# Scores of four sets in one batch instead of two, a fourth relu buffer, and the tower's large weights loaded late into freed room

## The chip, the cores and the metric

The kernel runs on one core of a Trainium2 chip. The metric is the device time of one execution in microseconds (us). Engines are called as in the profile: PE (TensorE, its weight loads PEld), ACT (ScalarE), DVE (VectorE), POOL (GpSimd), SP (the queue that issues plain DMAs). fp32 matmuls run as two recorded instructions each; fp32r ones as one.

## The reference

1024 samples, 33 embedding fields of 128 numbers each. For each sample all 528 pairs of fields are multiplied element by element, sent through an attention layer, scored against the sample's gnn vector, weighted by the softmax of the scores and summed; then a three-layer tower follows.

```python
e = stack([tbl_f[ids[:, f]] for f in range(33)], axis=1)
inner = e[:, row] * e[:, col]                          # 1024 x 528 x 128
fm = relu(einsum('bpd,ad->bpa', inner, attn_W) + attn_b)
scores = einsum('ba,bpa->bp', gnn_feature, fm)
attn = softmax(scores, axis=1)
attn_output = einsum('bp,bpd->bd', attn, inner) * 100.0
h = concatenate([gnn_feature, attn_output, gnn_feature], axis=1)
h = maximum(h @ W_top1 + b_top1, 0.0)                  # 384 -> 512
h = maximum(h @ W_top2 + b_top2, 0.0)                  # 512 -> 256
y = h @ W_top3
```

## The kernel before

Four samples make a set, four sets a block, eight blocks (32 sets) a tile: 256 sets, 64 blocks, 8 tiles. One loop over e = 0, 2, 4, ... 254 stands on each engine, written out in its own fixed order; semaphores tie them together. For set s:

- DVE multiplies the pairs, 128 x 2112 values of x (`product`, L401). x has a ring of three sets, so `product(s)` waits for the first half of set s-3 on PE.
- Most of x is split in two parts for exact fp32r matmuls. ACT writes `high` = -x (`make_high`, L554; 1056 columns for odd s, 1408 for even), DVE the rest of high (`end_high`, L408) and the first 1056 columns of low (`remainder`, L415). The other 704 columns of low are made by DMA: SP copies x into low (`copy_end`, L255), POOL issues a DMA that adds high to it (`end_remainder`, L327).
- PE does half A of the set (`main_a`): one plain chunk of 352 columns (L684, two instructions) and two chunks of three passes each (L674, L675, L676); then half B (`main_b`): three chunks of three passes. The second and third chunk of B need the DMA's part.
- ACT applies relu to each half (`relu`, L546), 128 x 1056 values from three PSUM banks into fm, a ring of three sets.
- PE scores the set (`score`, L726): 16 instructions on four 32-column parts of the array, accumulated in two more banks over a tile. Everything else PE does uses the array as 128 columns.

The six main banks are two slots of three. The turns A(s), B(s) and the side turn S(m) take the two slots alternately (`turns`, `slot`), and a turn waits for the emptying of the turn two before it (`free_slot`). In a run of halves without a side turn, A(s) thus waits for relu A(s-1), and B(s) for relu B(s-1).

The side turn stands in each block's first iteration, after A(e) (e divisible by 4). PE transposes the next block's gathered embeddings (L756) and does the weighted sum of the block ten before (`final`, L742, from block 10 on). ACT copies the transposes into `fields` (`copy_side`, L565, L566, L570); DVE multiplies and sums the finals (`side_sums`). At a tile's first block DVE takes the maximum of the scores (L444), ACT the exponentials (L587, ahead of relu B(e)) and one normalization (L595, ahead of relu B(e+1)); at e+2 ACT does three more normalizations between relu A and `make_high`, and DVE turns the result (L460).

PE's iteration before is: A(e), the side turn if e is divisible by 4, scores of sets e-2 and e-1, B(e), A(e+1), B(e+1). ACT's is:

```python
if e > 0: relu("B", e - 1)
if e + 1 >= WHOLE: make_high(e + 1)
relu("A", e)                       # then copy_side, if any
if 0 < e < SETS - 2: make_high(e + 2)
relu("B", e)                       # exponentials stand ahead of it at t == 0
relu("A", e + 1)
```

The tower's weights (L271 to L275: w1 768 KB, w2 512 KB, three small ones) are loaded by SP after the copies of sets 2 to 7; DVE adds and scales w1 at e = 8 (L506, L507). After set 255 come two side turns, the last scores, the last softmax, and the tower interleaved with the last tile's weighted sums.

Of the kernel before, what the change touches and what calls it, by code (L numbers as in the profile page):

```python
# [7 lines left out]
HIDDEN1, HIDDEN2 = 512, 256  # L8


def dlrm_tower_kernel(nc, gnn_t, ids_cols, table_base, table, w_top1, b_top1, w_top2, b_top2, w_top3, attn_w_t,
# [13 lines left out]
    P = 128  # L25
# [4 lines left out]
    BSETS = 4  # L30
# [10 lines left out]
    PLAIN = CHUNK  # L41
    SPLIT = 2 * HALF - PLAIN
    BY_DVE = SPLIT - 2 * CHUNK
    X_RING, SPLIT_RING, FM_RING = 3, 3, 3
    FIELD_RING, EMB_RING, EMB_SEMS = 12, 13, 4
    WHOLE = 2
    WARM_UP, WARM_BETWEEN = 16, 4
# [5 lines left out]
    LANE = (BATCH - P) // GROUPS  # L53
    DIAG_RING, DIAG_PART = 4 * BSETS, 2 * BSETS
    DIAG_PARTS = TSETS // DIAG_PART

    with ExitStack() as ctx:
        def sb(name, shape, dt=fp32):
            return ctx.enter_context(nc.sbuf_tensor(name, shape, dt))
# [26 lines left out]
        minus_w_high = sb("minus_w_high", [P, GNN], fp32r)  # L86
        minus_w_low = sb("minus_w_low", [P, GNN], fp32r)
        attn_bias = sb("attn_bias", [P, 1])
        w1 = sb("w1", [P, 3, HIDDEN1])
        w2 = sb("w2", [P, HIDDEN1 // P, HIDDEN2])  # L90
        w3 = sb("w3", [P, HIDDEN2 // P])
        b1 = sb("b1", [P, HIDDEN1 // P])
        b2 = sb("b2", [P, HIDDEN2 // P])
# [1 line left out]
        total = sb("total", [P, 2])  # L95
        result = sb("result", [P, LANE])
        last_result = sb("last_result", [1, P])

        x_flat = x[:, :, :].rearrange("p s n -> p (s n)")
        h1 = x_flat[:, 0:4 * BATCH].rearrange("p (m b) -> p m b", m=4)  # L100
# [92 lines left out]
        def side_within(s):  # L193
            return 0 if s == 2 else (s // BSETS if s % BSETS == 0 and s > 0 else None)
# [38 lines left out]
        def block_landed(eng, n):  # L233

            uses = len([k for k in range(1, n + 1) if k % EMB_SEMS == n % EMB_SEMS])
            eng.wait_ge(gathered[n % EMB_SEMS], 16 * BSETS * uses)
# [3 lines left out]
        @block.sync  # L240
        def _(sp):
            sp.dma_start(ids_raw, ids_cols).then_inc(index_loaded, 16)
            sp.dma_start(attn_w[:, :], attn_w_t).then_inc(consts_loaded, 16)
            sp.dma_start(attn_bias[:, :], attn_b).then_inc(consts_loaded, 16)

            for v in range(BSETS):
                sp.wait_ge(first_gathered[v], 16)
            sp.dma_start(gnn[:, :], gnn_t).then_inc(gnn_loaded, 16)

            def copy_end(s):  # L250

                sp.wait_ge(product_ready, formed(s))
                if s >= SPLIT_RING + WHOLE:
                    sp.wait_ge(main_done, 2 * (s - SPLIT_RING) + 2)
                sp.dma_start(low[:, s % SPLIT_RING, BY_DVE:SPLIT].bitcast(fp32),  # L255
                             x[:, s % X_RING, PLAIN + BY_DVE:2 * HALF]).then_inc(end_copied[s % SPLIT_RING], 16)

            def fill_diag(T, part):

                sp.wait_ge(weights_turned, T + 1)  # L260
                wait(sp, final_filled, TBLOCKS * T + 2 * (part - 1))
                for g in range(GROUPS):
                    q, at = slice(TSETS * g, TSETS * (g + 1)), DIAG_PART * (part % 2)
                    sp.dma_start(diag[q, at:at + DIAG_PART, g, :],
                                 normed_t[q, DIAG_PART * part:DIAG_PART * (part + 1), :]).then_inc(
                                     diag_filled[part % 2], 16)

            for s in range(WHOLE, 2 * BSETS):
                copy_end(s)
            block_landed(sp, 1)  # L270
            sp.dma_start(w1[:, :, :], w_top1.rearrange("(k p) n -> p k n", p=P)).then_inc(tower_loaded, 16)  # L271
            sp.dma_start(w2[:, :, :], w_top2.rearrange("(k p) n -> p k n", p=P)).then_inc(tower_loaded, 16)
            sp.dma_start(w3[:, :], w_top3).then_inc(tower_loaded, 16)
            sp.dma_start(b1[:, :], b_top1).then_inc(tower_loaded, 16)
            sp.dma_start(b2[:, :], b_top2).then_inc(tower_loaded, 16)  # L275
            for s in range(2 * BSETS, SETS):
                copy_end(s)
                T, t = s // TSETS - 1, s % TSETS
                if T >= 0 and t == 6:
                    fill_diag(T, 0)  # L280
                elif T >= 0 and t > DIAG_PART and t % DIAG_PART == 1:
                    fill_diag(T, t // DIAG_PART)
            flat = out.rearrange("b o -> o b")
            sp.wait_ge(layer_copied, TOWER_JOBS.index(lanes[0]) + 1)
            for g in range(GROUPS):
                sp.dma_start(flat[:, LANE * g:LANE * (g + 1)], result[TSETS * g:TSETS * g + 1, :]).then_inc(stored, 16)
            sp.wait_ge(layer_copied, len(TOWER_JOBS))
            sp.dma_start(flat[:, BATCH - P:BATCH], last_result[:, :]).then_inc(stored, 16)
            sp.wait_ge(stored, 16 * (GROUPS + 1))
# [77 lines left out]
        def _(dve):  # L367
# [112 lines left out]
            for e in range(0, SETS, 2):  # L480
                T, t = e // TSETS, e % TSETS
                if e + 2 < SETS:
                    product(e + 2)
                    end_high(e + 2)
                if e > 2:
                    remainder(e + 1)
                m = side_within(e)
                if m is not None:
                    side_sums(m)
                if t == 0 and T >= 1:  # L490
                    softmax_max(T - 1)
                if e + 3 < SETS:
                    product(e + 3)
                if e + 2 < SETS:
                    remainder(e + 2)
                if e + 3 < SETS:
                    end_high(e + 3)
                if e == 0:
                    remainder(3)
                if t == 0 and T >= 1:  # L500
                    softmax_scale(T - 1)
                if t == 2 and T >= 1:
                    softmax_turn(T - 1)
                if e == 2 * BSETS:
                    dve.wait_ge(tower_loaded, 80)
                    nc.vector.tensor_tensor(w1[:, 0, :], w1[:, 0, :], w1[:, 2, :], ALU.add).then_inc(w1_summed, 1)  # L506
                    nc.vector.tensor_scalar(w1[:, 1, :], w1[:, 1, :], 100.0, None, ALU.mult).then_inc(w1_summed, 1)  # L507
            T = TILES - 1
            side_sums(BLOCKS)
            side_sums(BLOCKS + 1)  # L510
            softmax_max(T)
# [12 lines left out]
        def _(act):  # L524
# [92 lines left out]
            for e in range(0, SETS, 2):  # L617
                T, t = e // TSETS, e % TSETS
                if e > 0:
                    relu("B", e - 1)  # L620
                if e + 1 >= WHOLE:
                    make_high(e + 1)
                relu("A", e)
                if e == 0:
                    copy_first(BSETS - 1)
                m = side_within(e)
                if m is not None:
                    copy_side(m)
                if t == 2 and T >= 1:
                    for part in (1, 2, 3):  # L630
                        normalize(T - 1, part)
                if 0 < e < SETS - 2:
                    make_high(e + 2)
                if t == 0 and T >= 1:
                    exponentials(T - 1)
                relu("B", e)
                relu("A", e + 1)
                if e == 0:
                    make_high(2)
                if t == 0 and T >= 1:  # L640
                    normalize(T - 1, 0)
            relu("B", SETS - 1)
            exponentials(TILES - 1)
            for part in range(NORM_OPS):
                normalize(TILES - 1, part)
            act.wait_ge(tower_loaded, 80)
            for job in range(len(TOWER_JOBS)):
                tower(job)
                if job in TOWER_DIAG:
# [5 lines left out]
        def _(pe):  # L655
# [126 lines left out]
            for e in range(0, SETS, 2):  # L782
                main_a(e)
                if e == 0:
                    transpose_first(2)
                    transpose_first(3)
                m = side_within(e)
                if m is not None:
                    side(m)
                if e > 0:  # L790
                    score(e - 2)
                    score(e - 1)
                main_b(e)
                main_a(e + 1)
                main_b(e + 1)
            side(BLOCKS)
            side(BLOCKS + 1)
            score(SETS - 2)
            score(SETS - 1)

            def tower(job):
                cols, layer, m = TOWER_JOBS[job]
                if layer == 0:
                    terms = [(w1[:, 0, m * P:(m + 1) * P], gnn[:, cols]), (w1[:, 1, m * P:(m + 1) * P], attn_out[:, cols])]
                elif layer == 1:
                    terms = [(w2[:, k, m * P:(m + 1) * P], h1[:, k, cols]) for k in range(HIDDEN1 // P)]
                else:
                    terms = [(w3[:, k:k + 1], h2[:, k, cols]) for k in range(HIDDEN2 // P)]
# [16 lines left out]
                last.then_inc(layer_filled, 1)  # L825

            T = TILES - 1
            pe.wait_ge(tower_loaded, 80)
            pe.wait_ge(w1_summed, 2)
            pe.wait_ge(relu_done, 2 * SETS)  # L830
            pe.wait_ge(final_summed, TBLOCKS * T)
# [60 lines left out]
```

## Time and profile before

| | us |
|---|---|
| median of 3 runs | 1219.27 |
| lowest, highest | 1218.19, 1221.98 |
| profiled execution | 1218.4 |
| its span, first to last instruction | 1216.6 |
| mean granted TensorE clock | 0.999 of full speed |
| DMA | mean 171 GB/s, 16 engines about 75% busy |

The time of the profiled execution is 1.8 us more than its span. Busy time of an engine is an average over the span; whether an engine sets the pace is read from the idle time and from the chain of waits, which goes back from the last instruction to whatever released each one.

### The profile page before, as it was taken

What the parts mean: (1) busy time and instruction counts of PE and PEld (TensorE: products, weight loads), DVE (VectorE), ACT (ScalarE), POOL (GpSimd) and SP (SyncE); (2) the same over time, 40 slices, a digit from 0 to 9 for tenths busy, and PEclk for the clock granted to TensorE, in tenths of its full rate; (3) what the DMA queues carried; (4) which work ended last, traced back from release to release, by engine and by line L of the source; (5) the groups of instructions that cost most, each with busy time, mean ns of one, the idle gap of its engine ahead of it and who ended that gap; (6) DMA issues with size and microseconds to landing.
All of it is one profiled execution on the core that took longest, in us unless ns stands there. A gap on an engine that the chain in (4) does not pass through costs nothing.

```text
span 1216.6 us, 24644 instructions
## 1 busy us (share of the span) xinstructions
PE 1192.4 (98%) x9378; PEld 947.7 (78%) x9378; DVE 1104.2 (91%) x944; ACT 949.4 (78%) x1049; POOL 755.6 (62%) x654
## 2 busy tenths in 40 slices
PE   8899999999999999999999999999999999999999
PEld 6677877787777787788778787787877787787866
DVE  6789999999999999999999999999999999999953
ACT  4678887878877888878888778778788778878763
POOL 8677868657676656855667556767667556566200
PEclk9999999999999999999999999999999999999999
DMA  3777778777677777777778777777777777677720
GB/s 105 204 186 186 183 184 189 182 174 184 161 187 182 180 174 172 187 172 187 174 173 190 178 185 170 179 180 189 172 172 189 178 177 180 164 186 184 166 69 1
DMA packets 114270, 207.86 MB, mean 171 GB/s; under 512 B 43621, under 2 KB 44394, under 8 KB 114154
## 3 DMA queue, kind: packets, MB, share of 16 engines
q0 software_dynamic: 45024, 108.89, 47.2%
q1 hardware_dynamic: 68986, 97.41, 23.3%
q8 instruction: 75, 1.23, 0.4%
q14 instruction: 41, 0.34, 0.1%
q10 hardware_dynamic: 144, 0.00, 0.0%
HBM read 19.34 MB, written 0.00 MB: 16 GB/s over the span
## 4 chain that ended last, share of the span: by engine, by line
PE 66%; DMA 10%; DVE 7%; POOL 7%; issue 4%; ACT 3%; SPq 1%; DVEq 0%; POOLq 0%; ACTq 0%
PE scores_psum L726 14%; PE main_psum L674 13%; PE main_psum L676 11%; PE main_psum L675 11%; PE main_psum L684 9%; DMA low<-high 6%; DMA low<-x 5%; DVE x L401 4%; POOL emb L295 4%; PE main_psum L742 3%; PE main_psum L823 2%; PE main_psum L756 2%; POOL low L327 1%; ACT fm L546 1%; DVE normed_t L460 1%
## 5 line engine op out<-in xcount | busy, mean ns | idle before, releaser
L546 ACT ACTIVATE fm<-main_psum,attn_bias 128x1056 f32<-128x1056 f32 x512 | 582.8, 1140 | 223.3 <-PE main_psum L676 221.4
L401 DVE TENSOR_TENSOR x<-fields 128x2112 f32<-128x2112 f32 (+1 forms) x257 | 601.3, 2341 | 3.5 <-ACT fields L570 1.4
L674 PE MATMUL main_psum<-high,minus_w_high 128*128 128x352 f32 x1270 | 496.9, 391 | 19.2 <-DMA low<-high 12.4
L295 POOL DMA_INDIRECT emb<-table,index x256 | 445.7, 1741 | 68.1 <-issue 55.0
L327 POOL DMA_DIRECT2D low<-high x254 | 240.6, 947 | 339.1 <-DMA low<-x 214.4
L676 PE MATMUL main_psum<-low,attn_w_high 128*128 128x352 f32 x1270 | 412.2, 325 | 0.0
L675 PE MATMUL main_psum<-high,minus_w_low 128*128 128x352 f32 x1270 | 411.7, 324 | 0.0
L415 DVE TENSOR_TENSOR low<-x,high 128x1056 fp32r<-128x1056 f32 x254 | 318.5, 1254 | 52.7 <-ACT high L554 49.4
L674 PEld LDWEIGHTS main_psum<-high,minus_w_high 128*128 128x128 f32 x1270 | 239.4, 188 | 114.4 <-ACT fm L546 32.4
L554 ACT ACTIVATE high<-x 128x1408 fp32r<-128x1408 f32 x254 | 312.3, 1230 | 2.4 <-DVE x L401 2.4
L675 PEld LDWEIGHTS main_psum<-high,minus_w_low 128*128 128x128 f32 x1270 | 239.5, 189 | 26.6 <-issue 0.2
L726 PE MATMUL scores_psum<-fm,gnn_col 128*32 128x264 f32 x4096 | 254.4, 389 | 0.0
L676 PEld LDWEIGHTS main_psum<-low,attn_w_high 128*128 128x128 f32 x1270 | 239.1, 188 | 0.0
L684 PE MATMUL main_psum<-x,attn_w 128*128 128x352 f32 x520 | 204.6, 476 | 0.3 <-DVE x L401 0.2
L726 PEld LDWEIGHTS scores_psum<-fm,gnn_col 128*32 128x32 f32 x4096 | 120.0, 109 | 93.6 <-issue 15.7
L408 DVE TENSOR_SCALAR high<-x 128x352 fp32r<-128x352 f32 x254 | 112.7, 444 | 14.5 <-PE main_psum L676 1.4
L684 PEld LDWEIGHTS main_psum<-x,attn_w 128*128 128x128 f32 x520 | 87.0, 189 | 12.6 <-ACT fm L546 0.4
L318 POOL COPY gnn_col<-gnn 128x16 f32<-128x16 f32 x64 | 71.1, 1110 | 0.0
L742 PE MATMUL main_psum<-diag,emb 128*128 128x132 f32 x480 | 64.1, 277 | 0.2 <-ACT fm L546 0.2
L742 PEld LDWEIGHTS main_psum<-diag,emb 128*128 128x128 f32 x480 | 59.0, 190 | 2.0 <-issue 1.5
L423 DVE TENSOR_TENSOR weighted<-main_psum,fields 128x528 f32<-128x528 f32 x60 | 42.1, 701 | 17.9 <-PE main_psum L742 17.8
L428 DVE TENSOR_REDUCE attn_out<-weighted 128x16 f32<-128x528 f32 x64 | 45.0, 703 | 2.2
(69 smaller groups left out, 360.8 us busy)
## 6 DMA issues: line engine op xcount, KB each, us to landing
low<-x SPq DMA_DIRECT2D x254, 352.0 KB
low<-high POOLq DMA_DIRECT2D x254, 352.0 KB
emb<-table,index POOLq DMA_INDIRECT x256, 4.0
diag<-normed_t SPq DMA_DIRECT2D x112, 33.0 KB
w<-w_top SPq DMA_DIRECT2D x1, 768.0 KB, 7.6
gnn<-gnn_t SPq DMA_DIRECT2D x1, 512.0 KB, 3.9
w<-w_top SPq DMA_DIRECT2D x1, 512.0 KB, 8.1
weighted<-ids_cols SPq DMA_DIRECT2D x1, 132.0 KB, 2.3
```

The lines of the kernel that those rows point to most:

```text
L295: nc.gpsimd.indirect_dma_start(out=emb[:, n % EMB_RING, v, :], out_offset=None, in_=table, in_offset=bass.IndirectOffsetOnAxis(ap=index[:, ...
L327: nc.gpsimd.dma_start(out=low[:, s % SPLIT_RING, BY_DVE:SPLIT].bitcast(fp32), in_=high[:, s % SPLIT_RING, BY_DVE:SPLIT].bitcast(fp32), acc ...
L401: nc.vector.tensor_tensor(to.rearrange("p (g k i) -> p g k i", g=rows, k=SHIFTS), left, right, ALU.mult).then_inc(product_ready, 1)
L415: nc.vector.tensor_tensor(low[:, s % SPLIT_RING, 0:BY_DVE], x[:, s % X_RING, PLAIN:PLAIN + BY_DVE], high[:, s % SPLIT_RING, 0:BY_DVE].bitc ...
L546: nc.scalar.activation(fm[:, s % FM_RING, HALF * part:HALF * (part + 1)].rearrange("p (c n) -> p c n", c=3), main_psum[:, at:at + 3, 0:CHU ...
L554: nc.scalar.activation(high[:, s % SPLIT_RING, 0:by_act(s)], x[:, s % X_RING, PLAIN:PLAIN + by_act(s)], ACT.Copy, scale=-1.0).then_inc(hig ...
L674: nc.tensor.matmul(to, minus_w_high[:, :], h, start=True, stop=False)
L675: nc.tensor.matmul(to, minus_w_low[:, :], h, start=False, stop=False)
L676: return nc.tensor.matmul(to, attn_w_high[:, :], l, start=False, stop=True)
L684: last = nc.tensor.matmul(main_psum[:, at + c, 0:CHUNK], attn_w[:, :], x[:, s % X_RING, CHUNK * c:CHUNK * (c + 1)], start=True, stop=True)
L726: last = nc.tensor.matmul(scores_psum[TSETS * g:TSETS * (g + 1), c, 0:BANKED], gnn_col[:, n % 2, v, g, :], fm[:, s % FM_RING, cols], start ...
L742: last = nc.tensor.matmul(banks[:, v // 2, at:at + MOVING], emb[:, n % EMB_RING, v, :], diag[:, t % DIAG_RING, :, :].rearrange("p g i -> p ...
```

## The change

- `FM_RING` goes from 3 to 4. `relu("A", s)` waits for `scored >= s - FM_RING + 1`, so now for the score of set s-4 instead of s-3.
- PE scores four sets at once in each block's first iteration, after the side turn, and none at e+2; the last four sets are scored after the last two side turns.
- On ACT the copies of the transposes move ahead of `relu("A", e)`, except in the first block.
- w1 and w2 lose their own room. w1 is loaded into three places of the embedding ring, w2 into two of the `fields` ring, when the last tile has freed them; all tower loads stand on SP behind the last `copy_end`. DVE waits for all seven before it adds and scales w1, ahead of the last two side sums.

```diff
-    X_RING, SPLIT_RING, FM_RING = 3, 3, 3
+    X_RING, SPLIT_RING, FM_RING = 3, 3, 4
+    TOWER_PARTS = 7
...
-        w1 = sb("w1", [P, 3, HIDDEN1])
-        w2 = sb("w2", [P, HIDDEN1 // P, HIDDEN2])
+        w1_home = [(BLOCKS - FINAL_LAG - 3 + k) % EMB_RING for k in range(3)]
+        w2_home = (BLOCKS - FINAL_LAG - 2) % FIELD_RING
+        w1 = [emb[:, place, :, :].rearrange("p m n -> p (m n)") for place in w1_home]
...
-            block_landed(sp, 1)
-            sp.dma_start(w1[:, :, :], ...)      # and w2, w3, b1, b2
+            for to, source in ((w3, w_top3), (b1, b_top1), (b2, b_top2)):
+                sp.dma_start(to[:, :], source).then_inc(tower_loaded, 16)
+            for k in range(3):
+                sp.wait_ge(final_filled, BLOCKS - FINAL_LAG - 3 + k + 1)
+                sp.dma_start(w1[k], w_top1[P * k:P * (k + 1), :]).then_inc(tower_loaded, 16)
+            sp.wait_ge(final_multiplied, BLOCKS - FINAL_LAG)
+            sp.dma_start(w2, w_top2.rearrange("(k p) n -> p k n", p=P)).then_inc(tower_loaded, 16)
...
-                if e == 2 * BSETS:
-                    dve.wait_ge(tower_loaded, 80)
-                    ...
+            dve.wait_ge(tower_loaded, 16 * TOWER_PARTS)      # behind the loop, then L506, L507
...
+                m = side_within(e)                           # ACT
+                if m is not None and e >= BSETS:
+                    copy_side(m)
                 relu("A", e)
...
-                if e > 0:                                    # PE
-                    score(e - 2)
-                    score(e - 1)
+                if e > 0 and e % BSETS == 0:
+                    for s in range(e - BSETS, e):
+                        score(s)
...
-            score(SETS - 2)
-            score(SETS - 1)
+            for s in range(SETS - BSETS, SETS):
+                score(s)
```

## Rows read from the trace of the kernel before

**Rows 1.** The page, busy time by engine: us (share of the span), instructions
```profile
PE 1192.4 (98%) x9378; PEld 947.7 (78%) x9378; DVE 1104.2 (91%) x944; ACT 949.4 (78%) x1049; POOL 755.6 (62%) x654
```
**Rows 2.** Stretches: us, then busy us (instructions) of PE, PEld, DVE, ACT, POOL
```profile
303.07:321.84 18.77, 18.16 (x147) 14.39 (x145) 17.86 (x18) 16.80 (x22) 10.42 (x12) 1.00 0.69 168
649.74:667.59 17.85, 17.85 (x146) 14.42 (x145) 16.70 (x15) 14.28 (x16) 11.48 (x13) 1.00 0.74 178
```
**Rows 3.** Chain of waits, one block: start us, us, what
```profile
646.46 0.16 PE main_psum L676
...
648.08 0.69 PE main_psum L684 x2
...
649.74 0.44 PE main_psum L756 x4
650.17 0.90 PE main_psum L742 x8
651.08 1.92 PE scores_psum L726 x32
653.00 0.36 PE main_psum L674
...
654.65 0.59 PE main_psum L684 x2
```
**Rows 4.** Timeline of PE, first and last eight instructions of one batch of scores
```profile
641.20 0.65 PE L726 MATMUL scores_psum<-fm,gnn_col 128*32 128x264 f32 x8
...
642.56 0.63 PE L726 MATMUL scores_psum<-fm,gnn_col 128*32 128x264 f32 x8
```
**Rows 5.** Timeline of ACT around that batch: start us, us, instruction [idle before, releaser]
```profile
639.75 1.14 ACT L546 ACTIVATE fm<-main_psum,attn_bias 128x1056 f32<-128x1056 f32 x1 [0.83 <-PE main_psum L676]
640.79 1.08 ACT L554 ACTIVATE high<-x 128x1056 fp32r<-128x1056 f32 x1
641.76 1.14 ACT L546 ACTIVATE fm<-main_psum,attn_bias 128x1056 f32<-128x1056 f32 x1
642.79 1.38 ACT L554 ACTIVATE high<-x 128x1408 fp32r<-128x1408 f32 x1
645.10 1.14 ACT L546 ACTIVATE fm<-main_psum,attn_bias 128x1056 f32<-128x1056 f32 x1 [0.93 <-PE main_psum L676]
646.72 1.14 ACT L546 ACTIVATE fm<-main_psum,attn_bias 128x1056 f32<-128x1056 f32 x1 [0.47 <-PE main_psum L676]
648.12 1.15 ACT L546 ACTIVATE fm<-main_psum,attn_bias 128x1056 f32<-128x1056 f32 x1 [0.26 <-PE main_psum L676]
```
**Rows 6.** Line L756: duration ns min/median/max, first and last start
```profile
L756 PE MATMUL main_psum<-ident,emb x252: 270/272/275, 21.9 to 1139.5; 128*128 128x128 f32 x126
```
**Rows 7.** Chain of waits at a tile's first block
```profile
306.40 0.72 DVE neg_max L444
...
308.59 0.98 ACT fm L546
...
309.61 0.43 PE main_psum L674
```
**Rows 8.** Timeline of ACT in the same block
```profile
311.39 0.77 ACT L595 ACTIVATE normed<-weights,total 128x544 f32<-128x544 f32 x1 [0.61 <-DVE total L454]
312.06 1.13 ACT L546 ACTIVATE fm<-main_psum,attn_bias 128x1056 f32<-128x1056 f32 x1
...
314.06 1.12 ACT L546 ACTIVATE fm<-main_psum,attn_bias 128x1056 f32<-128x1056 f32 x1
315.09 1.13 ACT L595 ACTIVATE normed<-weights,total 128x240 f32<-128x240 f32 x3
316.11 1.37 ACT L554 ACTIVATE high<-x 128x1408 fp32r<-128x1408 f32 x1
317.38 2.16 ACT L546 ACTIVATE fm<-main_psum,attn_bias 128x1056 f32<-128x1056 f32 x2
```
**Rows 9.** Chain of waits, a copy of x just after the tower's loads
```profile
44.59 9.13 DMA low<-x
```
**Rows 10.** The page, a tower load: KB, us to landing
```profile
w<-w_top SPq DMA_DIRECT2D x1, 512.0 KB, 8.1
```

More of the change, by code:

```diff
@@ L97, in dlrm_tower_kernel @@
         last_result = sb("last_result", [1, P])
+        w1_home = [(BLOCKS - FINAL_LAG - 3 + k) % EMB_RING for k in range(3)]
+        w2_home = (BLOCKS - FINAL_LAG - 2) % FIELD_RING
+        assert EMB_RING >= FINAL_LAG + 3 and FIELD_RING >= FINAL_LAG + 2 and w2_home + 1 < FIELD_RING
+        w1 = [emb[:, place, :, :].rearrange("p m n -> p (m n)") for place in w1_home]
+        w2 = fields[:, w2_home:w2_home + 2, :, :].rearrange("p a b w -> p (a b w)")[
+            :, 0:HIDDEN1 // P * HIDDEN2].rearrange("p (k n) -> p k n", k=HIDDEN1 // P)
         x_flat = x[:, :, :].rearrange("p s n -> p (s n)")
@@ L269, in _ @@
                 copy_end(s)
-            block_landed(sp, 1)
[L271 to L275, printed above, removed]
             for s in range(2 * BSETS, SETS):
@@ L503, in _ @@
                     softmax_turn(T - 1)
-                if e == 2 * BSETS:
-                    dve.wait_ge(tower_loaded, 80)
-                    nc.vector.tensor_tensor(w1[:, 0, :], w1[:, 0, :], w1[:, 2, :], ALU.add).then_inc(w1_summed, 1)
-                    nc.vector.tensor_scalar(w1[:, 1, :], w1[:, 1, :], 100.0, None, ALU.mult).then_inc(w1_summed, 1)
             T = TILES - 1
+            dve.wait_ge(tower_loaded, 16 * TOWER_PARTS)
+            nc.vector.tensor_tensor(w1[0], w1[0], w1[2], ALU.add).then_inc(w1_summed, 1)
+            nc.vector.tensor_scalar(w1[1], w1[1], 100.0, None, ALU.mult).then_inc(w1_summed, 1)
             side_sums(BLOCKS)
@@ L625, in _ @@
                     copy_first(BSETS - 1)
-                m = side_within(e)
-                if m is not None:
+                if m is not None and e < BSETS:
                     copy_side(m)
@@ L645, in _ @@
                 normalize(TILES - 1, part)
-            act.wait_ge(tower_loaded, 80)
+            act.wait_ge(tower_loaded, 16 * TOWER_PARTS)
             for job in range(len(TOWER_JOBS)):
@@ L803, in tower @@
                 if layer == 0:
-                    terms = [(w1[:, 0, m * P:(m + 1) * P], gnn[:, cols]), (w1[:, 1, m * P:(m + 1) * P], attn_out[:, cols])]
+                    terms = [(w1[0][:, m * P:(m + 1) * P], gnn[:, cols]), (w1[1][:, m * P:(m + 1) * P], attn_out[:, cols])]
                 elif layer == 1:
@@ L827, in _ @@
             T = TILES - 1
-            pe.wait_ge(tower_loaded, 80)
+            pe.wait_ge(tower_loaded, 16 * TOWER_PARTS)
             pe.wait_ge(w1_summed, 2)
```

## The prediction

> **What bounds the kernel now.** First the busy times of the page: PE 98%, DVE 91%, ACT 78% [rows 1]. PE leads, but 98% busy in records that overlap doesn't say that it never waits. So next the busy time in single blocks. An ordinary block lasts 17.85 us, PE busy in all of it; ACT is busy for 14.28 us, DVE for 16.70 [rows 2]. Then the chain of waits inside that block: all PE, piece after piece [rows 3]. I read prices from it as distances between ends: a pass 0.16 us (0.161 over many), the plain chunk of an A 0.59, transposes 0.44, finals 0.90, a batch of two scores 1.92, and 0.36 instead of 0.16 for the first pass behind a batch. So A is 0.59 + 6 x 0.161 = 1.56, B is 9 x 0.161 = 1.45, and four sets are 12.04. With 0.44 + 0.90 for the side turn, 2 x (1.92 + 0.20) for two batches and 2 x 0.10 for the plain chunk that takes 0.69 where it follows B directly, the block is 17.82: the sum closes on 17.85.
>
> The 0.10 is the key to the rest. A's relu starts 0.10 after A ends (646.62, then 646.72), takes 1.14, and the next A ends its plain chunk 0.91 after that relu's end (647.86, then 648.77) [rows 3, 5]. PE has only one half of work (1.45) beside that. So there is no slack at all between PE and ACT in a run of halves, even with ACT free at once. For a B the rule is seen at a tile's start: relu ends at 309.57, the first pass 0.47 later at 310.04 [rows 7]. There ACT was late and PE stood.
>
> Where ACT does its other work today is in the timeline: after B(e-1) it runs relu, high, relu, high without a gap (639.75 to 644.17) and then still idles 0.93 us, because PE meanwhile does the batch of scores [rows 5]. That batch is the cover for one `make_high`. The same holds in both halves of a block.
>
> Blocks over the span: the transposes' first start is 21.9 and the last 1139.5 [rows 6]. From 303.1 (block 16) to block 62 there are 46 blocks in 836 us; six of them start a tile at about 18.77 [rows 2], so the 40 others take 18.09, 0.24 over the floor of 17.85, in stray waits.
>
> **The batch of four, PE's side.** The first and last eight score instructions of a batch start 1.36 us apart, six steps of four instructions [rows 4]: 0.227 a step, 1.81 for two more sets. A batch of four is 1.92 + 1.81 = 3.73, then 0.20. That replaces 2 x 2.12 = 4.24 by 3.93: PE saves 0.31 us a block. If nothing else moved, 64 blocks would give 20 us.
>
> **The same, with ACT.** What is lost is the cover at e+2. I walk an ordinary block in ends of work, t = 0 at the end of B(e-1). Starts of ACT behind each other come from [rows 5, 8]: high 1.04 after a relu, relu 0.97 after a short high, high 1.03 after a relu, relu 1.27 after a long high.
> - PE: A(e) 1.56, transposes 2.00, finals 2.90, scores 6.63, B(e) 8.28 (0.36 + 8 x 0.161), A(e+1) 9.84, B(e+1) 11.29.
> - ACT: relu B(e-1) 0.04, high(e+1) 1.08, then the copies, which now stand first and wait for the transposes, about 2.1 to 3.0 (about 0.9 for the three, an estimate; anything up to 1.8 fits before relu A). Relu A(e) now waits for set e-4's score: 2.90 + 1.02 = 3.92, to 5.06; high(e+2) to 6.4. All of it is over before 8.28, so the new wait on ACT costs nothing; if the scores came 2 us later it would begin to.
> - Then relu B(e) 8.32, relu A(e+1) 9.94 to 11.08, relu B(e+1) 11.33 to 12.47, high(e+3) 12.37, relu A(e+2) 13.34 to 14.48, high(e+4) 14.37, relu B(e+2) 15.64 to 16.78.
> - PE: A(e+2) needs relu A(e+1): plain chunk at 11.99, end 12.96. B(e+2) ends 14.41. A(e+3) would have its plain chunk at 15.00, but relu A(e+2) gives 14.48 + 0.91 = 15.39: 0.39 lost, end 16.36. B(e+3) would have its first pass at 16.52, but relu B(e+2) gives 16.78 + 0.47 = 17.25: 0.73 lost, end 18.54.
>
> The block takes 18.54 instead of 17.85: +0.69. The terms: -0.31 for the switches, -0.10 for A(e), which no longer waits for a relu, +1.12 for the two new waits.
>
> DVE in this walk: it multiplies for e+4 only when A(e+1) is done, 9.9 to 12.3, before high(e+4) wants it at 14.37. Its busy 16.7 fit in 18.54. The remainder of e+3 waits for high(e+3) and ends near 14.8, before 15.39. These are covered, the last by 0.6. The DMA part of e+3 is copied from 8.4 on, when B(e) frees its place; it is wanted at 17.4.
>
> **A tile's first block.** The normalization starts 4.99 us after the maximum (306.40 to 311.39) [rows 7, 8]. The maximum now starts at 6.66, the normalization at 11.65, relu B(e+1) 0.67 later at 12.32; high 13.35, relu A(e+2) 14.32, three normalizations 15.35, high 16.37, relu B(e+2) 17.64 to 18.78 [rows 8]. B(e+3) has its first pass at 19.25 and ends at 20.54. Against 18.77 that is +1.77; before, the batch at e+2 covered the normalizations.
>
> **The stray waits.** Most were for the DMA's part of low. PE now stands for 1.1 us on ACT in every block, and these waits fall into that. Bounds: all 0.24 of some 44 blocks gone (-10.6), or none. I take the first, since DMA has the longer block.
>
> **The copies moved, and the ring of four.** Counted above; by themselves nothing, bounds -0.1 and +0.1 a block.
>
> **The loads.** At the start 1280 KB leave the stretch where a copy took 9.13 us [rows 9]. Gain between 0 and 5; I take 2, and 1 for the batch absent at e = 2. At the end they are issued when copy 255 is, about 8.3 into the last block; a load took 8.1 to land [rows 10], some seven issues go ahead, so all have landed by about 20, where DVE waits for them. The side sums behind that wait are wanted by the scores' end at 18.5 + 1.8 + 3.7 = 24. Hidden, by some 2 us; if not, 0 to 5. The last batch has two more sets: +1.8.
>
> **Sum.** 52 ordinary blocks x 0.69 = 35.9; 7 tile starts x 1.77 = 12.4; last two blocks 1.4; stray waits -10.6; start -3; end +1.8. Together +37.9: a span of 1254.5, with the 1.8 around it 1256.3. The median stood 0.9 above the profiled execution: 1257.
>
> **Rivals.**
> 1. PE's saving comes through, ACT keeps up. For it: PE is the chain, ACT idles 20% of a block [rows 2]. Against it: that idle time lies beside the batches. The time: 64 x 0.31 = 20 less, and 3 at the start: 1196. It decides below a delay of 0.41 us a block on PE. The Trainium skill, "TensorEngine Tiling (Array Packing)", Key Properties, says that a change of tiling mode drains the array; by that rule fewer batches are a plain gain, and the trace agrees that each exit costs (0.36 against 0.16). The Trainium skill, "Trainium Kernel Development and Optimization", Best Practices, speaks against it: tiling speeds up the arithmetic but not the emptying of PSUM; the 0.10 behind each B is that in this trace.
> 2. About no change: only A(e+3) is late (0.39) and B(e+3) is not, for instance if high(e+4) slips behind. Then a block is 17.81, and the stray waits decide: 1208 to 1222.
> 3. Slower still: the DMA part of e+3 comes late. The copy starts at 8.4, POOL must first clear and fill gnn columns and issue a gather; with the 9.13 of [rows 9] the copy alone would end at 17.5. That decides B(e+3) from 17.4 on. At 1 us a block, for instance: 1257 + 55 = 1312. Against it: that row lies in a crowded stretch, and ordinary copies must be far quicker or the present 17.85 couldn't hold.
>
> **Chances.** Forecast 0.73, rival 1 0.12, rival 2 0.06, rival 3 0.09. The forecast's own range, with the stall between 0.5 and 0.9 a block and the stray waits kept or gone, is 1242 to 1272. The whole range reaches toward rivals 2 and 3: 1220 to 1276. What can be told from no change is 0.3%, 3.7 us; faster 0.14, same 0.04, slower 0.82.
>
> **What would show it.** Ordinary blocks of about 18.5 in the distances of L756; PE waiting for ACT's relu (L546) before L684 and L674 some 0.4 and 0.7 us in each block; ACT without idle time from relu B(e+1) to relu A(e+3); scores in pieces x64 of 3.7 us with one exit of 0.2; DVE idle time grown to about 1.5 us a block; no wait for the loads beyond 2 us at the end. It is wrong if the block falls below 17.85, if PE's new waits are for DMA or DVE, or if tile starts cost no more than other blocks.

## The result, and the profile after

The changed kernel takes 1260.86 us (median of 4 runs, 1260.5 to 1262.11) against 1219.45 for the kernel before in the same session (4 runs): ratio 1.0335, 95% interval 1.0318 to 1.0351. Forecast was 1257, range 1220 to 1276. The profiled execution took 1260.5 us, its span 1258.7, at a mean granted clock of 0.999 as before. An experiment below that names no ratio was executed once; the kernel before spread over 1217.3 to 1225.0 us in those sessions, apart from one execution of 4100 us that the ratios leave out, so single times are read beside the block lengths of their traces.

Busy time by engine on the page of the changed kernel (answers to [rows 1]):

```profile
PE 1196.4 (95%) x9378; PEld 954.2 (76%) x9378; DVE 1106.6 (88%) x944; ACT 945.5 (75%) x1049; POOL 686.5 (55%) x654
```

Its view of waits: who waited for whom, us in total, times, longest.

```profile
PEld main_psum L685 <- ACT fm L554: 60.5, 75, 1.8
PE main_psum L685 <- ACT fm L554: 38.0, 68, 1.5
...
PEld main_psum L695 <- ACT fm L554: 26.2, 61, 0.6
```

Instructions and busy time hardly moved: PE 1196.4 us for 1192.4, ACT 945.5 for 949.4. What is new is waiting, and it is PE waiting for ACT's relu, 61 times ahead of the plain chunk of an A (L695) and 68 to 75 times ahead of the first pass of a B (L685). That is about once a block each, as there are 64 blocks. (PEld is the wait of the weight load in front of the same matmul; the two overlap and are not added.)

One ordinary block in the chain of waits of the changed kernel (answers to [rows 3]), passes left out:

```profile
214.17 0.59 PE main_psum L695 x2
215.73 0.44 PE main_psum L767 x4
216.16 0.90 PE main_psum L753 x8
217.07 3.70 PE scores_psum L737 x64
220.76 0.36 PE main_psum L685
222.42 0.59 PE main_psum L695 x2
...
227.49 1.13 ACT fm L554
228.62 1.26 ACT high L562
229.88 1.04 ACT fm L554
...
230.97 0.43 PE main_psum L685
...
234.26 0.44 PE main_psum L767 x4
```

From one block's transposes to the next one's it is 234.26 - 215.73 = 18.53 us; before, 17.85. One batch of 3.70 and one exit of 0.36 stand where two batches stood, as the change says. But the chain, all PE before, now leaves PE in the second half of the block and goes through ACT: relu A(e+2), high(e+4), relu B(e+2), and only then B(e+3). The timeline of ACT over the same stretch shows the queue (answers to [rows 5]):

```profile
222.45 1.14 ACT L554 ACTIVATE fm<-main_psum,attn_bias 128x1056 f32<-128x1056 f32 x1 [1.88 <-PE main_psum L687]
224.07 1.14 ACT L554 ACTIVATE fm<-main_psum,attn_bias 128x1056 f32<-128x1056 f32 x1 [0.48 <-PE main_psum L687]
225.47 1.14 ACT L554 ACTIVATE fm<-main_psum,attn_bias 128x1056 f32<-128x1056 f32 x1 [0.26 <-PE main_psum L687]
226.51 1.07 ACT L562 ACTIVATE high<-x 128x1056 fp32r<-128x1056 f32 x1
227.49 1.13 ACT L554 ACTIVATE fm<-main_psum,attn_bias 128x1056 f32<-128x1056 f32 x1
228.51 1.37 ACT L562 ACTIVATE high<-x 128x1408 fp32r<-128x1408 f32 x1
229.78 2.17 ACT L554 ACTIVATE fm<-main_psum,attn_bias 128x1056 f32<-128x1056 f32 x2
```

ACT idles 1.88 us while PE does the batch, with nothing left that it may start, and has no idle time from 225.47 on, where PE wants relus. The same idle time of ACT, in the wrong place.

A tile's first block in the changed kernel, from its transposes' start at 308.32 to the next block's at 328.86 us, takes 20.54 us; before 18.77 [rows 2]. Its ACT rows (answers to [rows 8]):

```profile
318.57 0.77 ACT L603 ACTIVATE normed<-weights,total 128x544 f32<-128x544 f32 x1 [0.61 <-DVE total L463]
...
322.27 1.12 ACT L603 ACTIVATE normed<-weights,total 128x240 f32<-128x240 f32 x3
323.30 1.36 ACT L562 ACTIVATE high<-x 128x1408 fp32r<-128x1408 f32 x1
324.57 2.15 ACT L554 ACTIVATE fm<-main_psum,attn_bias 128x1056 f32<-128x1056 f32 x2
```

Relu B(e+2) starts at 324.57 behind three normalizations and a `make_high`.

### The profile page after: what moved, and what is told of

It is laid out like the page before. It is cut to its first block, busy times and chain, and to the rows that moved or that the text cites. A ratio compares the mean times of both kernels' runs of the same rounds, so it can differ in the third digit from the quotient of the medians.

```text
span 1258.7 us, 24645 instructions
## 1 busy us (share of the span) xinstructions
PE 1196.4 (95%) x9378; PEld 954.2 (76%) x9378; DVE 1106.6 (88%) x944; ACT 945.5 (75%) x1049; POOL 686.5 (55%) x654
## 4 chain that ended last, share of the span: by engine, by line
PE 63%; ACT 19%; issue 8%; DMA 5%; POOL 3%; DVE 2%; ACTq 0%; DVEq 0%; SPq 0%; POOLq 0%
PE scores_psum L737 18%; PE main_psum L685 12%; ACT fm L554 10%; PE main_psum L687 10%; PE main_psum L686 9%; ACT high L562 8%; PE main_psum L695 6%; PE main_psum L753 4%; DMA low<-high 3%; PE main_psum L767 2%; PE main_psum L834 2%; POOL emb L304 2%; DMA low<-x 1%; DVE x L410 1%; ACT normed L603 1%
## 5 line engine op out<-in xcount | busy, mean ns | idle before, releaser
L685 PE MATMUL main_psum<-high,minus_w_high 128*128 128x352 f32 x1270 | 495.5, 390 | 48.1 <-ACT fm L554 38.0
L304 POOL DMA_INDIRECT emb<-table,index x256 | 371.7, 1452 | 68.4 <-issue 60.7
L685 PEld LDWEIGHTS main_psum<-high,minus_w_high 128*128 128x128 f32 x1270 | 240.0, 189 | 128.7 <-ACT fm L554 60.5
L737 PE MATMUL scores_psum<-fm,gnn_col 128*32 128x264 f32 x4096 | 241.2, 388 | 0.0
L695 PE MATMUL main_psum<-x,attn_w 128*128 128x352 f32 x520 | 208.2, 483 | 8.5 <-ACT fm L554 2.2
L737 PEld LDWEIGHTS scores_psum<-fm,gnn_col 128*32 128x32 f32 x4096 | 127.0, 110 | 90.8 <-issue 1.5
L695 PEld LDWEIGHTS main_psum<-x,attn_w 128*128 128x128 f32 x520 | 85.4, 189 | 34.7 <-ACT fm L554 26.2
L327 POOL COPY gnn_col<-gnn 128x16 f32<-128x16 f32 x64 | 76.6, 1196 | 0.0
L432 DVE TENSOR_TENSOR weighted<-main_psum,fields 128x528 f32<-128x528 f32 x60 | 42.1, 701 | 12.1 <-PE main_psum L753 12.0
```

The lines of the kernel that those rows point to most:

```text
L304: nc.gpsimd.indirect_dma_start(out=emb[:, n % EMB_RING, v, :], out_offset=None, in_=table, in_offset=bass.IndirectOffsetOnAxis(ap=index[:, ...
L685: nc.tensor.matmul(to, minus_w_high[:, :], h, start=True, stop=False)
L695: last = nc.tensor.matmul(main_psum[:, at + c, 0:CHUNK], attn_w[:, :], x[:, s % X_RING, CHUNK * c:CHUNK * (c + 1)], start=True, stop=True)
L737: last = nc.tensor.matmul(scores_psum[TSETS * g:TSETS * (g + 1), c, 0:BANKED], gnn_col[:, n % 2, v, g, :], fm[:, s % FM_RING, cols], start ...
```

## The experiments

Theory: the batch of four uncovers ACT's `make_high` in the second half of the block, and that alone costs the time. Rivals: another part of the change costs it; or the burst as such does, through DVE or the DMA part of low.

**Scores back in batches of two.**

```diff
 kernel after
-                if e > 0 and e % BSETS == 0:
-                    for s in range(e - BSETS, e):
-                        score(s)
+                if e > 0:
+                    score(e - 2)
+                    score(e - 1)
```

> The changed kernel with the scores back in batches of two sets at every iteration; the ring of four relu sets, the copies ahead of relu A and the late loads stay. My theory (the batch of four alone costs the time, because it uncovers ACT's make_high at e+2): ordinary blocks 17.85 us again, tile starts 18.8, and with the 3 to 4 us that the start gained and about 1 us lost to the late loads the time is 1215 to 1219. Rival (the moved copies, the ring or the late loads cost a good part): above 1225, blocks above 18.0.

Measured: 1218.29 us, ratio to the kernel before 0.9987 (0.9971 to 1.0003). Ordinary blocks are at 17.85 us again, tile starts at 18.77. So the loss hangs on the batch of four. One detail went against the theory that the other edits are free: blocks 1 to 7, which have no finals, took 17.20 instead of 16.95. With a batch of only two behind the transposes, the copies ahead of relu A(e) make B(e) wait: the chain there runs through the copies (70.78 us) and relu A(e) to PE (72.83).

**Less of high written by ACT**, in the changed kernel and in the kernel before.

```diff
+                width = 16 if s >= 12 and s % BSETS in (0, 3) else by_act(s)
-                nc.scalar.activation(high[:, s % SPLIT_RING, 0:by_act(s)], x[:, s % X_RING, PLAIN:PLAIN + by_act(s)],
+                nc.scalar.activation(high[:, s % SPLIT_RING, 0:width], x[:, s % X_RING, PLAIN:PLAIN + width],
```

> The changed kernel, with ACT writing only 16 columns of high instead of 1056 or 1408 for the sets e+3 and e+4 of each block (from set 12 on); the rest of high keeps old values, so this part of the computation is left out. My theory: relu A(e+2) and relu B(e+2) no longer queue behind make_high, PE's two waits for them go, and what is left is PE's own work: 12.04 + 1.34 + 3.93 + three times 0.11 = 17.64 us a block, below the 17.85 of before; time about 1202. Rival (the burst itself, DVE's products or the DMA part of low set 18.54): the block stays at 18.3 or more, time above 1245.

> Control: the kernel before with the same part of high left out. My theory: there make_high stands beside the batches of scores and PE does not wait for it, so ordinary blocks stay at 17.85 and the time falls by no more than the stray waits and some of the tile starts, 1205 to 1219. Rival (less work on ACT speeds PE in any schedule): blocks fall by as much as in the changed kernel, 0.9 us, time about 1165.

Measured: 1238.53 us for the changed kernel, 1223.61 for the kernel before. In the control the undisturbed blocks stay at 17.84 to 17.85: ACT's work was covered there, as expected. But its time lies above the expected 1205 to 1219. Tile starts fell from 18.76 to 18.08, while the stray waits did not go: from block 9 on the 47 ordinary blocks stand 17.2 us over 17.85 together, 9.9 in the kernel before, and PE waits longer for the addition of high to low (18.2 us of its weight loads between 195 and 1140 us, 12.3 before). Why these grew is not shown. The changed kernel fell by 22 us, but to blocks of about 18.0 and not to 17.64; only a few touched 17.61. Its time fits neither the forecast of 1202 nor the rival's 1245. So the walk was right on ACT and left out what comes next. The chain of the changed kernel with less high shows it, one block, passes left out:

```profile
675.74 0.44 PE main_psum L768 x4
...
677.18 3.70 PE scores_psum L738 x64
...
682.61 3.39 DMA low<-x
...
686.29 4.68 DMA low<-high
...
691.02 0.43 PE main_psum L686
```

B(e) ends at 682.55. That frees the place of low for set e+3; the copy starts there, the addition follows, and B(e+3) gets its second chunk 8.4 us after B(e)'s end. This is rival 3's mechanism. It lies under ACT's wait: it gives a block of 18.0, ACT's order one of 18.54.

**`make_high(e+4)` behind relu B(e+2).**

```diff
 kernel after, ACT
+                late = e % BSETS == 2
-                if 0 < e < SETS - 2:
+                if 0 < e < SETS - 2 and not late:
                     make_high(e + 2)
...
                 relu("B", e)
+                if 0 < e < SETS - 2 and late:
+                    make_high(e + 2)
                 relu("A", e + 1)
```

> The changed kernel with make_high(e+4) behind relu B(e+2) instead of ahead of it, nothing left out. Walk: relu B(e+2) 14.45 to 15.59, high 15.49, relu A(e+3) 16.76 to 17.90, so B(e+3) no longer waits and ends at 17.81, while A(e+4) waits for 17.90 + 0.91 = 18.81 instead of 18.40. The block is 17.81 + 0.41 = 18.22, tile starts 20.15, time 1241. If DVE or the DMA part set the block it stays at 18.54 and 1261; if the delay of DVE's remainder(e+4) behind the later high bites, the block is above 18.3.

Measured: 1249.71 us. Busy time in stretches of this kernel, a tile's first block, the one behind it, and an ordinary one; columns as in [rows 2]:

```profile
756.37:776.49 20.12, 18.77 (x147) 14.43 (x145) 17.83 (x18) 16.96 (x22) 12.50 (x11) 1.00 0.64 157
776.49:796.20 19.71, 18.20 (x146) 14.42 (x145) 19.46 (x16) 14.29 (x16) 14.18 (x11) 1.00 0.74 173
738.18:756.37 18.19, 18.07 (x145) 14.50 (x144) 16.90 (x15) 14.40 (x16) 11.29 (x11) 1.00 0.72 175
```

18.19 against the walked 18.22, 20.12 against 20.15. Moving one instruction behind another, with no work taken away, gives back a third of a microsecond a block: it is the order. The block behind a tile start was missed: 19.71, DVE busy 19.46 of it. In the changed kernel that block was 18.54, perhaps because ACT had held PE back longer in the tile's first one; that was only argued. The chain there, with its turn of the weights (L469):

```profile
774.97 0.50 DVE high L417
775.47 2.10 DVE normed_t L469
777.57 2.20 DVE x L410
...
786.61 2.28 DVE x L410
...
789.50 4.03 DMA low<-high
...
793.57 0.43 PE main_psum L688
```

DVE's debt from the softmax reaches PE one block later through the DMA part. Of the seven blocks behind a tile start five stand 1.3 to 1.6 us over 18.20 and two 0.4, 8.0 us together; the time was 8.7 above expectation.

**The same, and 352 columns of high(e+4) given to DVE.**

```diff
-            return SPLIT - (2 if s % 2 else 1) * CHUNK
+            return SPLIT - (2 if s % 2 or s % BSETS == 0 else 1) * CHUNK
```

> The changed kernel with make_high(e+4) behind relu B(e+2) and 352 of its columns given to DVE, nothing left out. ACT's walk alone gives 17.92 a block. But the run with less high showed a second limit: the copy for e+3 starts at B(e)'s end (8.28), takes 3.4, the addition 0.3 + 4.7, so B(e+3) can take its second chunk only at 16.7 to 17.2 and the block is 18.0. Expected: most blocks at 17.95 to 18.1, tile starts below 20.1, the blocks behind them long (19.5, as in the run with the later high), time 1235 to 1245. Rival (ACT is the only limit): blocks at 17.92 throughout and time 1228 or less.

Measured: 1246.48 us, 1.5 above the expected interval. Most ordinary blocks are between 17.9 and 18.15, tile starts 19.83, six of the seven blocks behind a tile start 19.5 to 20.1. The chain goes through the copy and the addition again (426.59 to 435.68 us, for instance). So this repair of ACT's order runs into the second limit, and doesn't reach 17.85.

**The copies behind relu A(e) again.**

```diff
-                m = side_within(e)
-                if m is not None and e >= BSETS:
-                    copy_side(m)
                 relu("A", e)
...
-                if m is not None and e < BSETS:
+                m = side_within(e)
+                if m is not None:
                     copy_side(m)
```

> The changed kernel with the copies of the transposes behind relu A(e) again. By the walk relu A(e) waits for the score of set e-4 until 3.92 either way, then 5.06, copies to 5.9, high(e+2) to 7.2, all before B(e) ends at 8.28: the block stays 18.54, time 1261. Rival (the copies ahead are what delays ACT and PE): blocks fall below 18.4.

Measured: 1263.64 us, ordinary blocks 18.53, tile starts 20.54. Nothing changes: beside a batch of four the copies' place is free.

**The DMA part of low cut to 16 columns**, in the changed kernel alone, and together with the less high in the changed kernel and in the one before.

```diff
+                stop = BY_DVE + (16 if s >= 12 else SPLIT - BY_DVE)
-                sp.dma_start(low[:, s % SPLIT_RING, BY_DVE:SPLIT].bitcast(fp32),
-                             x[:, s % X_RING, PLAIN + BY_DVE:2 * HALF])
+                sp.dma_start(low[:, s % SPLIT_RING, BY_DVE:stop].bitcast(fp32),
+                             x[:, s % X_RING, PLAIN + BY_DVE:PLAIN + stop])
...      (the same for the addition of high)
```

> The changed kernel with only the DMA part of low cut to 16 columns (the rest left out), ACT as it is. My theory: ACT's order alone sets 18.54, the DMA wait lies under it, so ordinary blocks stay at 18.54 and tile starts at 20.54; time 1250 to 1259. Rival (DMA had a share in the 18.54): blocks below 18.4.

> The changed kernel with both limits under the burst lightened: ACT writes 16 columns of high for sets e+3 and e+4, and the DMA part of low moves 16 of its 704 columns (from set 12 on; both parts of the computation are left out). My theory: above 17.64 us (PE's own work) stand two waits, ACT's order (18.54) and behind it the copy and addition that start when B(e) frees its place (18.0). With both light the block is 17.64, the saving of 0.2 a block that the fewer changes of mode promise appears, and the time is 1195 to 1205. Rival (DVE's products, 17 us a block plus their waits for PE, are a third limit): blocks of 17.8 or more.

> Control: the kernel before with the same two parts left out. The ordinary block is PE's 17.82 to 17.85; only the stray waits go (0.24 in each of some 44 blocks), time 1203 to 1212. If the stray waits stay, they were not DMA's.

Measured: 1255.02, 1201.07 and 1204.92 us. In the chain of the changed kernel with the small DMA alone, the transposes start 18.52 us apart:

```profile
629.70 0.44 PE main_psum L769 x4
...
648.22 0.44 PE main_psum L769 x4
```

With both cut, 17.62 apart:

```profile
637.55 0.44 PE main_psum L770 x4
638.89 3.70 PE scores_psum L740 x64
...
655.17 0.44 PE main_psum L770 x4
```

And the kernel before with both cut, 17.86:

```profile
641.64 0.44 PE main_psum L759 x4
...
659.50 0.44 PE main_psum L759 x4
```

This accounts for an ordinary block. In the batch-of-four order PE's own work is 17.63 (17.64 by the sum). The DMA part raises it to 18.0, ACT's order to 18.53, and of the two only the later one counts: cutting DMA alone gives nothing in an undisturbed block, cutting ACT's work alone gives what lies between them. In the batch-of-two order PE's own work is 17.85 and neither limit rises above it. The saving promised by fewer changes of mode exists, 0.22 us a block, and can be had only where neither of them binds.

At the tiles a third limit stands behind these two. With both parts cut, a tile's first block and the one behind it take 18.66 and 18.87 us in the batch-of-four order, 18.09 and 18.17 in the batch-of-two order. The chain of the former, in the block behind the tile start, goes through DVE's product and its part of low:

```profile
328.32 2.35 DVE x L412
330.68 1.18 DVE low L426
...
331.90 0.43 PE main_psum L688
```

That takes back 1.3 us a tile, so even without ACT's and DMA's limits the two kernels lie only 3.9 us apart, 1201.07 and 1204.92.

**The late loads alone**, and with a fourth place for low.

```diff
 kernel after, batches of two, copies behind relu A
-    X_RING, SPLIT_RING, FM_RING = 3, 3, 4
+    X_RING, SPLIT_RING, FM_RING = 3, 3, 3
```

> The kernel before with the late loads alone: w1 and w2 in freed room, all tower loads behind copy 255, DVE's scaling of w1 behind the loop; ring of three relu sets, batches of two, copies behind relu A. Expected: the start gains 3 to 5 us (the second and third block fall from 20.1 and 18.8 to about 17), ordinary blocks stay 17.85, the first blocks without finals go back from the 17.20 of the two-set run with the copies ahead to 16.95; the last block loses about 1 us where the loads meet the last addition of high to low. Time 1214 to 1217. Rival: the loads' late arrival holds DVE's side sums and the end costs 5 us or more, time above 1219.

```diff
 kernel with the late loads alone
-    X_RING, SPLIT_RING, FM_RING = 3, 3, 3
+    X_RING, SPLIT_RING, FM_RING, LOW_RING = 3, 3, 3, 4
-                if s >= SPLIT_RING + WHOLE:
-                    sp.wait_ge(main_done, 2 * (s - SPLIT_RING) + 2)
+                if s >= LOW_RING + WHOLE:
+                    sp.wait_ge(main_done, 2 * (s - LOW_RING) + 2)
```

> The late loads alone plus a fourth place for low (7 KB of the freed room), so that the copy of x into low for set s waits for B(s-4) instead of B(s-3); batches of two, nothing left out. My theory: the stray waits of PE in the kernel before (0.24 us in each of some 44 blocks) come from the DMA part of low, which starts only when B(s-3) frees the place; with a fourth place they go and blocks stand at 17.85: 1206 to 1210. Rival (the DMA queues are simply full, or the product is what the copy waits for): mean block unchanged, 1214 to 1218.

Measured: 1216.39 us, ratio 0.9960 (0.9943 to 0.9978), and 1216.66, ratio 0.9973 (0.9958 to 0.9989). The late loads alone beat both kernels, by 0.4% against the kernel before. The gain is at the start: block 9 begins at 171.9 us instead of 177.7. Busy time in the stretch from 22 to 75 us, first the kernel before, then the one with the late loads:

```profile
22.00:75.00 53.00, 45.93 (x347) 35.24 (x344) 42.46 (x34) 36.02 (x39) 36.78 (x32) 0.97 0.76 189
```

```profile
22.00:75.00 53.00, 50.65 (x397) 38.86 (x398) 45.91 (x37) 40.49 (x46) 46.37 (x37) 0.97 0.75 182
```

PE does 50 more instructions in the same 53 us. At the end this kernel loses 2.1 us from the last transposes on. The rival's mechanism is there, though smaller than its 5 us: the chain goes through the load of w2, and DVE starts on w1 only when it has landed at 1172.16.

```profile
1162.82 9.34 DMA fields<-w_top
```

The fourth place for low did nothing, and my theory of the stray waits falls: they do not come from waiting for the place. They are the DMA part's all the same. With that part small they are gone in both orders (the ordinary blocks from block 10 on stand 0.2 us over 18.54 together in the batch-of-four order; in the batch-of-two order 47 stand 1.8 us over 17.85, before 9.9), while with only ACT's part of high small in the kernel before they stayed. A long block of the kernel with the fourth place shows where the time goes; the product ends at 506.81:

```profile
506.83 3.50 DMA low<-x
...
510.62 6.47 DMA low<-high
...
517.13 0.43 PE main_psum L683
```

The copy starts right behind the product, as it does in the kernel before (963.33 us), and the addition takes 6.47 us, where 4.3 is the median in the changed kernel. In another long block of the kernel before the copy itself takes 6.00 us (from 376.88). What makes single transfers so long was not tried.

## Why the prediction was right

By its own steps, t = 0 at 214.17 in the block shown above:

- *The batch of four on PE.* 3.70 us for 3.73, exit 0.36. Held. Of the 0.31 saved, one more wait of 0.1 between a B and an A takes a part back: 17.85 - 17.63 = 0.22 is what the runs without the two limits show.
- *The walk of ACT.* Relu B(e) forecast 8.32, measured 8.28; relu A(e+1) 9.94 and 9.90; relu B(e+1) 11.33 and 11.30; high(e+3) 12.37 and 12.34; relu A(e+2) 13.34 and 13.32; high(e+4) 14.37 and 14.34; relu B(e+2) 15.64 and 15.61; first pass of B(e+3) done 17.25 and 17.23. Block 18.54 and 18.53.
- *Tile starts.* 20.54 forecast, 20.54 measured in six of the seven. The first, ahead of the finals, rose by 1.62 instead of 1.77.
- *The copies ahead of relu A.* Nothing, shown by putting them back. Beside a batch of two they would have cost 0.25 a block without finals.
- *DVE.* Covered in ordinary blocks, as said.
- *Stray waits.* The term that missed most. I let all of them go and took 10.6 us off. From block 9 on, 47 ordinary blocks stood 9.9 us over 17.85 before and still stand 3.8 us over 18.54. The reason given, that they fall into PE's wait for ACT, holds in part: with the DMA part small every ordinary block from block 10 on is at 18.52 to 18.65.
- *The start.* Up to block 9 the changed kernel is 1.0 us behind; without the 0.69 a block and the longer first tile start it would be some 5 us ahead. The forecast for the start was 3. The late loads alone gained 3.6 us in all (1216.39 against 1220.02 in their session).
- *The end.* 4.1 us longer, forecast 3.2. The loads do not hold DVE's side sums: w2 landed at 1213.2, the side sums were done at 1217.1, the scores at 1219.3. But they meet the last addition of high to low. In the chain of the last block:

```profile
1205.71 6.22 DMA low<-high
...
1211.97 0.43 PE main_psum L685
```

It took 6.22 us, the median of all being 4.3, and B(255) ended 0.9 us later than a usual B(e+3). I had looked only at who waits for the loads, not at what they may slow down. That the loads are the reason is likely, not shown: in the six other kernels with late loads whose chain holds this last addition it took 5.6 to 8.5 us, and in the kernel before it is not in the chain; but additions of 5.9 us stand in the changed kernel's chain far from any load as well (546.51, 660.57 and 1017.99 us).

The sum of spans was forecast as +37.9 and came out as +42.1: up to block 9 +1.0, 47 ordinary blocks +26.3, six tile starts +10.7, the end +4.1. The 4.2 between are the stray waits that stayed (+4.5) and the end (+0.9), less 1.2 by which the stretch up to block 9 came out better (+1.0 for +2.2). The 0.69 and the 1.77 came out as they were walked; that the total is as near as it is has some luck in it, since the start offset a part of the other misses.

Rival 1 was wrong for the reason given against it: the idle time of ACT lay beside the batches. PE's two slots of PSUM wait for a relu after each half, and a shorter way through the array does nothing for that. The Trainium skill, "Trainium Kernel Development and Optimization", Best Practices, says that tiling speeds up compute but not the emptying of PSUM. These runs agree: PE waits for ACT's relus, and the block is 0.69 us longer. Of rival 3 more must be said: its place and mechanism are real, and with ACT's part lightened they make the block 18.0; beside ACT's order they stayed hidden, except for the stray waits. My argument against it, that such lengths couldn't hold beside 17.85, was too quick. From B(e)'s end to the second chunk of B(e+3) the batch-of-two order leaves some 10.3 us (an estimate, from 654.65 and 667.59 in [rows 2, 3]), PE's own work in the batch-of-four order 8.4 (from the walk). A copy and addition of 8.4 us fit well into the first and just miss the second.

## What to carry to other kernels

A gap on the busiest engine can be the only time in which a second engine catches up. Before merging two such gaps into one, list what the other engines do beside each of them and whether that work may be started beside the merged one; a ring of three decides that as much as the order of instructions does. Walk one period with ends of work read from the trace; it came out here to some hundredths of a microsecond. What hides behind the first limit should be walked too: set the first wait to zero and look for the next. Here there were three, ACT's order, the DMA part and, at the tiles, DVE.

## What the runs showed of the hardware

Nothing that overturned a reading. Two numbers were new to me. Scores as 64 instructions on quarter arrays run at 3.70 us against 1.92 for 32, so the second half adds 1.78 or 0.22 per four instructions, against 0.23 inside a short batch [rows 4]; a batch of 64 has no penalty of its own. And an addition by DMA of 352 KB, 4.3 us in the median of the changed kernel, takes 5.9 to 6.7 at single places in the middle of these kernels, with no tower load near, and 6.2 beside 1280 KB of loads at the end.
